# Attention step: products with the values ahead of the scores of two steps later

## The diff under test

The call that issues the score matmuls of step G + 2 moves from ahead of the eight matmuls with the values to behind them. The wait for `norm` in the first step of a block now stands ahead of the scores too. Nothing else differs.

```diff
         te.wait_ge(q["ex"], G + 1)
-        if G + 2 < NSEQ * NG:
-            scores(te, k, G + 2)
         if kt == 0 and blk >= 1:
             te.wait_ge(q["norm"], blk)
         V = k.vres[:, (p * NKT + kt) * 130:(p * NKT + kt + 1) * 130]
...
         mm.then_inc(q["av_mm"], 1)
+        if G + 2 < NSEQ * NG:
+            scores(te, k, G + 2)
         if kt == 3 and blk >= 1:
             tensor_turn(te, k, blk - 1)
         tensor_fill(te, k, G)
```

## The computation

```python
q = (hidden_states @ wq + bq).reshape(B, T, NH, HD).transpose(0, 2, 1, 3)
k = (hidden_states @ wk).reshape(B, T, NH, HD).transpose(0, 2, 1, 3)
v = (hidden_states @ wv + bv).reshape(B, T, NH, HD).transpose(0, 2, 1, 3)
q, k = apply_rope(q, k, cos, sin)
scores = jnp.einsum('bhqd,bhkd->bhqk', q, k) * scale
attn = jax.nn.softmax(scores, axis=-1)
out = jnp.einsum('bhqk,bhkd->bhqd', attn, v)
...
x = x + _layernorm(_L0_attn_ref(_layernorm(x), ...))
x = x + _layernorm(_L0_ffn_ref(_layernorm(x), ...))
```

## Where the time went without the edit

| | before |
|---|---|
| time, median of 3 runs | 2936.73 us |
| lowest and highest | 2933.25, 3034.71 us |
| the profiled execution | 2929.88 us, span 2928.3 us |
| granted TensorE clock, mean | 0.944 |
| busy share of TensorE, ScalarE, VectorE | 84%, 57%, 48% |
| all exponentials, 1024 | 1056.6 us busy, 37.6 us idle before them |
| from 600 to 900 us (with projections) | 274 exponentials, ScalarE busy 286.89 us |
| from 1300 to 1400 us (without) | 99 exponentials, ScalarE busy 99.75 us |

### Profiler output for the unedited kernel

The page is one execution under the profiler, slowest core; times in us unless marked ns, Lnnn a source line. Parts: engine busy times, 40 slices in busy tenths (PEclk is TensorE's granted clock), DMA queues, the critical chain, the costliest instruction groups (busy, mean ns, idle before and its releaser), DMA issues.

```text
span 2928.3 us, 54621 instructions; the slowest of 8 cores (2917.3 to 2928.3 us)
## 1 busy us (share of the span) xinstructions
PE 2466.1 (84%) x19764; PEld 1221.7 (42%) x19764; DVE 1397.9 (48%) x2755; ACT 1663.5 (57%) x1845; POOL 258.7 (9%) x247
## 2 busy tenths in 40 slices
PE   1788789999999777677767767999989888999998
PEld 1445445455555444344322223444444333444443
DVE  4445313333333232341276665666566665555552
ACT  3333699999999999899643332222222332444441
POOL 0000000000000000000000001333233332000000
PEclk9998899999999999999976668999999999999999
DMA  5222100000000232750133322444343334345431
GB/s 141 61 67 58 30 2 13 13 12 13 13 13 2 88 109 73 174 159 9 56 109 107 104 79 94 135 135 138 114 173 119 122 113 155 130 139 163 158 130 65
DMA packets 130070, 262.59 MB, mean 90 GB/s; under 512 B 41361, under 2 KB 74129, under 8 KB 129682
## 3 DMA queue, kind: packets, MB, share of 16 engines
q1 hardware_dynamic: 127362, 244.43, 25.5%
q0 software_dynamic: 2448, 14.68, 3.0%
HBM read 198.26 MB, written 75.50 MB: 93 GB/s over the span
## 4 chain that ended last, share of the span: by engine, by line
PE 62%; ACT 17%; DVE 10%; issue 8%; DMA 2%; ACTq 0%; DVEq 0%; SPq 0%; POOLq 0%
PE p L735 15%; ACT ptil L1299 13%; PE pwx L699 12%; PE acc L545 7%; PE pw L624 6%; PE sc L523 6%; PE pcx L714 4%; PE pg L470 4%; PE pf L470 4%; ACT hsb L1390 2%; PE pf L474 1%; DMA xra<-x 1%; DVE bnbuf L1013 1%; DVE bnbuf L1014 1%; ACT xn L1347 1%
## 5 line engine op out<-in xcount | busy, mean ns | idle before, releaser
L1299 ACT ACTIVATE ptil<-sc,negM 128x1024 bf16<-128x1024 f32 x1024 | 1056.6, 1133 | 37.6 <-PE sc L525 32.5
L699 PE MATMUL pwx<-xn,w1c 128*128 128x512 bf16 x2048 | 465.5, 380 | 40.4 <-DVE hsc L1126 39.7
L523 PE MATMUL sc<-qres,kres 64*128 64x512 bf16 x1024 | 393.9, 385 | 122.0 <-ACT ptil L1299 119.9
L545 PE MATMUL acc<-vres,ptil 128*128 128x65 bf16 x8192 | 434.2, 196 | 45.5 <-DVE atok L903 44.6
L735 PE MATMUL p<-w2q,xn 128*128 128x512 bf16 x2048 | 445.2, 380 | 0.0
L545 PEld LDWEIGHTS acc<-vres,ptil 128*128 128x128 bf16 x8192 | 311.2, 98 | 285.1 <-issue 285.0
L525 PE MATMUL sc<-qres,kres 64*128 64x512 bf16 x1024 | 401.6, 392 | 0.0
L1390 ACT ACTIVATE hsb<-pcx,convb_s 128x512 bf16<-128x512 f32 x256 | 161.4, 685 | 380.2 <-PE pcx L714 380.2
L385 POOL TENSOR_SCALAR diag<-ident,convw_s 128x128 bf16<-128x128 bf16 x192 | 236.3, 1246 | 1047.1 <-ACTq L208 602.4
L699 PEld LDWEIGHTS pwx<-xn,w1c 128*128 128x128 bf16 x2048 | 196.5, 98 | 294.6 <-issue 71.5
L735 PEld LDWEIGHTS p<-w2q,xn 128*128 128x128 bf16 x2048 | 200.7, 98 | 240.9 <-issue 2.2
(11 more groups left out here) (163 smaller groups left out, 2228.9 us busy)
## 6 DMA issues: line engine op xcount, KB each, us to landing
wst<-w1t SPq DMA_DIRECT2D x64, 512.0 KB, 4.7
wst<-w2t SPq DMA_DIRECT2D x64, 512.0 KB, 4.3
hs_sp<-hsb SPq DMA_DIRECT2D x64, 512.0 KB, 2.9
xn<-hs_sp SPq DMA_DIRECT2D x32, 1024.0 KB, 11.4
xra<-x SPq DMA_DIRECT2D x32, 512.0 KB, 3.5
xrb<-x SPq DMA_DIRECT2D x32, 512.0 KB, 4.2
x_sp<-x2t SPq DMA_DIRECT2D x32, 512.0 KB, 2.9
w1c<-w1qt_sp SPq DMA_DIRECT2D x64, 256.0 KB, 4.4
```

The costliest lines, as they stand in the source:

```text
L523: te.matmul(sc[:, 0:512], k.kres[0:64, kb:kb + 128], k.qres[0:64, qb:qb + 512], start=True, stop=True, tile_position=(0, 0))
L545: mm = te.matmul(k.acc[:, h * 512 + t * 65:h * 512 + (t + 1) * 65], P[:, h * 512 + t * 128:h * 512 + (t + 1) * 128], V[:, h * 65:(h + 1) * ...
L699: mm = te.matmul(k.pwx[n % 3][:], k.w1c[m % 4][:, kc * 128:(kc + 1) * 128], k.xn[s][:, kc * T + j * 512:kc * T + (j + 1) * 512], start=(kc ...
L1299: a.activation(k.ptil[G % 3][:], k.sc[G % 2][:], AF.Exp, bias=k.negM[:, pi:pi + 1], scale=1.0).then_inc(q["ex"], 1)
```

## Measured

New time over old: 1.0408, so slower.

The kernel got slower by 4%: 3055.19 us (median of 4 runs) against 2960.11 us of the kernel before on the same chip; the ratio is 1.0408, with a 95% interval of 1.0378 to 1.0438. Some runs of every kernel had one die at a lower clock than the other, and the ratios leave those out; without them the kernel before takes 2930 to 2937 us and the changed one 3054 to 3056 us.

What follows compares the result with a forecast made beforehand. ScalarE's exponentials were taken to set the pace without projections, TensorE at about 1.10 us a step with them. Losses of 30, 16 and 30 us, with no gain, sum to 76 us: 3012 us, between 2972 and 3044.

Steps and rivals of the forecast that it cites:

- The loop without projections: 512 steps without projections: two-step loop grows from 1.76 to 2.12 us, 1.06 a step; about 30 us lost.
- The step in five without projection work: Steps with projections: in this one TensorE no longer catches up, waiting for the longer loop; about 0.3 us each, 30 us.
- The block's wait: Block ends without projections: scores then stand behind the products' wait for VectorE; some 0.5 us for each of 32 blocks, 16 us.
- The block's wait with projections: Block ends in the 512 steps with projections: the wait already costs 0.55 us there and stays; no added loss.
- The strongest way to a smaller loss: Projections and the loop's last hundredths absorbed, only blocks cost, some 10 us more: 2963 us; chance 0.25 for within 2%.

## Review

### Why the prediction was wrong

The main cause of the 4.1% is that the scores now stand behind the products in the loop between TensorE and ScalarE (exponential, products, scores, and the exponential two steps on). The loop got 0.36 us longer and no longer fits into the time of two exponentials (2.14 against 2.0 us). TensorE's pauses in it became longer, and its clock was at half for much of the steps without projections, which stretched the loop again, to 2.55 us. With the products first, but the scores first at the start of each block, the kernel already loses the whole of it (ratio 1.046, interval 1.032 to 1.060); held at full clock by one more matmul in each step without projections, that same order costs 1.7%. The prediction (3012 us, 2972 to 3044) had the direction and the loop right and fell short of the measured 3055 us: the sum had no term for the clock, and it set the wait at a block's start to nothing in the steps with projections.

- The loop without projections, forecast at 1.06 us a step and some 30 us: right. At full clock the changed kernel takes 2.14 us for two steps, and with the clock held up and the block's wait left out these 512 steps lose 29.3 us.
- The step in five without projection work, in which TensorE could catch up, forecast at 30 us: right in kind, too large. From one scores' start to the next, the median of these steps went from 0.68 to 1.03 us with the longer loop, but the steps with projections lose only 18.1 us by the order inside the block.
- The block's wait (the scores now stand behind the wait for VectorE's division) in the steps without projections, forecast at 16 us: right. With the clock held up, adding the wait costs 17.8 us there.
- The block's wait with projections, forecast as "stays", that is as nothing: this step failed. It costs 18.8 us more in 32 blocks, 0.6 us in each. The forecast took the 0.55 us that the exponential waits at a block's start in the kernel before for the whole price in either order. But there the scores of that step pass the wait and feed ScalarE during it; behind it they come late as well. One block of the changed order, with the clock held up outside the projections, shows it: the products' weight loads pause 1.20 us, and the next three idle times of ScalarE are 0.59, 0.83 and 0.60 us. TensorE is at half clock for a part of them, so some of the 18.8 us is clock.
- The clock, of which the sum had no term: the failure that carried the time out of the range. The forecast used rows at full clock alone, without saying why the clock would stay there. In the changed kernel the steps without projections ran at a granted clock of 0.57 and 0.81 where the kernel before had 0.92 and 0.97. One more matmul in each of these steps, read by nobody, brought the clock to 0.96 and 0.99 and the time from 3054.7 to 3015.4 us. So some 36 us of these steps, three tenths of the loss, are the price of the lower clock on top of the other terms. In the order without the block's wait the clock takes more (76.6 us on its slowest core), so the figure belongs to this kernel and not to the clock as such.
- The strongest way to a smaller loss, that the loop's last hundredths are absorbed and only the blocks cost (2963 us), did not come: with the wait moved ahead of the scores and nothing else, one run took 2977.7 us, 1.6% more than the kernel before, and the change took 3055.2.
- That the changed kernel with the clock held up took 3015.4 us, close to the forecast of 3012, is in part luck: the sum was 76 us against some 84 by the runs, with one term 12 us too large and another 19 us too small.

The Trainium skill (TensorE: Matmul & The Clock Gate, Part 1) says of TensorE's clock that "the default state is throttled, and activity releases the throttle". The trace agrees: 512 matmuls more moved the granted clock of the steps behind the projections from 0.81 to 0.99. The same page (A second HAM failure mode: psum-queue depth-cycling) tells of a kernel whose clock swung because TensorE idled briefly and often between groups of matmuls; this case looks alike, with weight loads that pause mostly 0.55 or 0.68 us a step and 1.20 us at a block's start.

What stays open: with half of the products ahead and the scores first at a block's start, the pace inside a block was that of the kernel before (1.01 us), and the kernel still took 1.4% more, 17 us of it behind the projections at a clock of 0.93 and 19 us in the steps with projections. Of 26 block starts at full clock behind the projections 11 were followed by a fall of the clock, where the kernel before has 3 of 26. Why pauses of nearly the same length (0.95 and 0.87 us) differ so, and what the 19 us are, was not isolated. Nor was it shown what keeps the clock low for long: with the scores last inside a block and first at its start, one core was at half clock for 219 us on end, while TensorE was busy for 195 of them.

### What to carry to other kernels

Before two streams of work on an engine are swapped, add up the loop that runs through the other engine (its work, the wake-up, what now stands ahead, the way back) and compare it with what the buffers allow, here two exponentials. Under it the pace inside a block did not change here (1.01 us), over it every step paid; but the order under it still cost 1.4%, so the sum is not all. A TensorE that waits longer in such a loop can lose its clock as well, so price the loop at both levels of the clock and look at TensorE's pauses. A wait that comes once a block belongs behind whatever work does not need it, so that the other engine is fed during the wait.

### What the hardware showed that was not expected

- Pauses of about a microsecond are followed by falls of the clock, in these kernels mostly the more often the longer they are. Counted are the block starts at full clock behind the projections, on the profiled core, that have no pause over 1.4 us nearby; the clock counts as fallen when its mean from 1 to 6 us behind the start of VectorE's division is below 1.

| kernel | longest pause of the weight loads near a block's start, us | clock fell |
|---|---|---|
| scores last, but first at a block's start, and one matmul more per step | 0.40 to 0.66 | 0 of 26 |
| scores last, but first at a block's start | 0.68 to 0.82 | 0 of 6 |
| before | 0.64 to 0.88 | 3 of 26 |
| the change with one matmul more per step | 0.88, once 1.20 | 0 of 26 |
| scores behind half of the products, but first at a block's start | 0.66 to 0.96 | 11 of 26 |
| the change | 1.20 | 14 of 21 |
| before, with the block's wait ahead of the scores | 1.35 | 23 of 26 |
| scores behind half of the products | 1.35 | 26 of 26 |

- The fall is not over when TensorE has work again. With half of the products ahead, a pause of 1.35 us was followed by some 6 us at half clock, in which TensorE was busy throughout from 1414 to 1420 us (2.00 of 2 us in each row) and ScalarE was the one to wait.
- The cores of one execution can run at different clocks with the same work: with the scores last inside a block and first at its start, they ranged from 0.870 to 0.919 and from 2998.3 to 3053.6 us. With the added matmul the same order gave 0.947 to 0.952 on all eight, and 2971.9 to 2981.1 us.
